# Down product of two chunks as seven block products instead of eight, with streamed weight blocks

### What does this kernel compute?

```python
def _weight_quant(w):
    scale = 1.0 / jnp.clip(jnp.mean(jnp.abs(w)), 1e-05)
    wq = jnp.clip(jnp.round(w * scale), -1.0, 1.0) / scale
    return w + jax.lax.stop_gradient(wq - w)

def _act_quant(x):
    scale = 127.0 / jnp.clip(jnp.max(jnp.abs(x), axis=-1, keepdims=True), 1e-05)
    xq = jnp.clip(jnp.round(x * scale), -128.0, 127.0) / scale
    return x + jax.lax.stop_gradient(xq - x)

def _bitlinear(x, w):
    return jnp.einsum('bsi,oi->bso', _act_quant(x), _weight_quant(w))
...
x = _layernorm(x + attention(x, W_q, W_k, W_v, W_o), axis=-1)
gate = jax.nn.silu(_bitlinear(x, w_gate))
up = _bitlinear(x, w_up)
x = _layernorm(x + _bitlinear(gate * up, w_down), axis=-1)
```

### What was edited?

Two chunks (256 rows) are taken together. Their rounded h is cut into four blocks A11, A12 (first chunk), A21, A22 (second chunk) of 128 x 2048, the ternary down matrix into four blocks of 2048 x 512, and the four output blocks come from seven block products of 16 matmuls each. Five of the products need a sum or difference of two A blocks, made by VectorE; five need one of two weight blocks, made by GpSimd when the weights are made ternary. All seven weight blocks lie in HBM and are streamed through three SBUF buffers of 1 MB, every pair of chunks anew. The products are put between the gate and up pieces of the next two chunks. The down units are now the first 32 of the 96, through three buffers of two units. Three products are copied out of PSUM by ScalarE and put together with the rest by VectorE and GpSimd.

```diff
 def unit_of(u):
-    if u < 64:
-        return u // 8 % 2, u % 8, u // 16
-    return 2, u - 64, 0
+    if u < 32:
+        return 2, u % 2 * 16 + u // 2, 0
+    v = u - 32
+    return v // 8 % 2, v % 8, v // 16
...
+PLACE = [6, 1, 0, 4, 5, 3, 2]
+DBANK = [3, 3, 2, 0, 2, 0, 1]
+SUM_OF = {0: 0, 3: 1, 4: 2, 5: 3, 6: 4}
+PRODUCT_OF_SUM = [0, 3, 4, 5, 6]
+def products_behind(c, p):
+    if c < 2:
+        return []
+    m = c // 2 - 1
+    if c % 2 == 0:
+        return {0: [(m, 0)], 1: [(m, 1)], 3: [(m, 2)], 5: [(m, 3)]}.get(p, [])
+    if c == NC - 1:
+        return {0: [(m, 4)], 7: [(m, 5), (m, 6)]}.get(p, [])
+    return {0: [(m, 4)], 2: [(m, 5)], 4: [(m, 6)]}.get(p, [])
 
...
-    w8_hbm = nc.dram_tensor("w8_hbm", [128, 32 * D], FP8, kind="Internal").ap()
+    w8_hbm = nc.dram_tensor("w8_hbm", [128, 7 * 16 * 512], FP8, kind="Internal").ap()
...
+    NTU = 3
+    NS1 = 5
+    NWB = 3
+    NSU = 4
...
-        wds = E2(nc.sbuf_tensor("wds", [128, 32 * D], FP8))
+        wb = [E2(nc.sbuf_tensor(f"wb{i}", [128, 16 * 512], FP8)) for i in range(NWB)]
+        s1x += [E2(nc.sbuf_tensor("s1x4", [C, D], F32))]
+        asum = [E2(nc.sbuf_tensor(f"asum{i}", [128, 16 * 128], BF16)) for i in range(NSU)]
+        scp += [E2(nc.sbuf_tensor(f"scp{i}", [C, 512], F32)) for i in range(1, 3)]
...
-        pd = [E2(nc.psum_tensor(f"pd{i}", [128, 512], F32)) for i in range(2)]
+        pd = [E2(nc.psum_tensor(f"pd{i}", [128, 512], F32)) for i in range(4)]
...
+        w8tu = [wus[:, 16384 + k * 4608:16384 + k * 4608 + 2048] for k in range(NTU)]
+        w8ab = [wus[:, 16384 + k * 4608 + 2048:16384 + (k + 1) * 4608] for k in range(NTU)]
...
             def w8_stores(i):
+                out = w8_hbm.rearrange("p (s k c) -> p s k c", s=7, k=16)
                 for u in quants_at(i):
-                    if u >= 64:
-                        ws, wn = unit_done(u)
-                        e.wait_ge(ws, wn)
-                        eng.dma_start(out=w8_hbm[:, (u - 64) * D:(u - 63) * D],
-                                      in_=p0w8[u % 2][:]).then_inc(d_w8[u % 2], 16)
+                    if u < 32 and u % 2 == 1:
+                        k = u // 2
+                        e.wait_ge(p_w8, 3 * k + 3)
+                        eng.dma_start(out=out[:, 0:5, k, :],
+                                      in_=w8ab[k % NTU].rearrange("p (s c) -> p s c", s=5)
+                                      ).then_inc(d_w8[k % NTU], 16)
+                        eng.dma_start(out=out[:, 5:7, k, :],
+                                      in_=w8tu[k % NTU].rearrange("p (s c) -> p s c", s=4)[:, 0:4:3, :]
+                                      ).then_inc(d_w8[k % NTU], 16)
...
+            def h_T(c):
+                if c >= 2:
+                    e.wait_ge(t_m, 7 * (c // 2 - 1) + 2 + c % 2)
+                    e.wait_ge(v_su, 5 * (c // 2))
+                for j in range(4):
+                    e.wait_ge(v_q2, 4 * c + j + 1)
+                    eng.dma_start(out=hqT[c % 2][:, j * 1024:(j + 1) * 1024].rearrange(
+                        "p (b t) -> p b t", b=8),
+                        in_=hq[:, j * 1024:(j + 1) * 1024], transpose=True
+                    ).then_inc(d_hT[j], 16)
...
+                        tile_sums(u // 2)
+            def tile_sums(k):
+                for u in (2 * k, 2 * k + 1):
+                    ws, wn = unit_done(u)
+                    e.wait_ge(ws, wn)
+                e.wait_ge(d_w8[k % NTU], 32 * (k // NTU))
+                tu, ab = w8tu[k % NTU], w8ab[k % NTU]
+                eng.tensor_tensor(ab[:, 0:1024], tu[:, 1024:2048], tu[:, 0:1024], ALU.subtract,
+                                  saturate=False).then_inc(p_w8, 1)
+                half = tu.rearrange("p (b c) -> p b c", b=4)
+                eng.tensor_tensor(ab[:, 1024:2048].rearrange("p (b c) -> p b c", b=2),
+                                  half[:, 0:4:2, :], half[:, 1:4:2, :], ALU.add,
+                                  saturate=False).then_inc(p_w8, 1)
+                eng.tensor_tensor(ab[:, 2048:2560], tu[:, 0:512], tu[:, 1536:2048], ALU.add,
+                                  saturate=False).then_inc(p_w8, 1)
...
+            def wb_load(n):
+                if n >= 7 * 16:
+                    return
+                if n >= NWB:
+                    e.wait_ge(t_m, n - NWB + 1)
+                eng.dma_start(out=wb[n % NWB][:],
+                              in_=w8_hbm[:, PLACE[n % 7] * 8192:(PLACE[n % 7] + 1) * 8192]
+                              ).then_inc(d_wb[n % NWB], 16)
+            def rsqrt2(c):
                 e.wait_ge(v_ag2, c + 1)
-                e.wait_ge(v_y, c - 1)
+                e.wait_ge(v_y, c)
                 eng.tensor_scalar(rstd2[:, 0:1], bnmvb[:, 1:2], 1e-5, None, ALU.add
                                   ).then_inc(p_rs, 1)
                 e.wait_ge(p_rs, 2 * c + 1)
                 eng.tensor_tensor(rstd2[:, 1:2], rstd2[:, 0:1], CNHALF, ALU.pow
                                   ).then_inc(p_rs, 1)
+            wait_first_part(e)
+            for n in range(NWB):
+                wb_load(n)
+            for m in range(16):
+                wb_load(7 * m + NWB)
+                wb_load(7 * m + 1 + NWB)
+                wb_load(7 * m + 2 + NWB)
+                e.wait_ge(s_cp, 3 * m + 2)
+                eng.tensor_tensor(scp[1][:], scp[1][:], scp[0][:], ALU.add).then_inc(p_ef, 1)
+                wb_load(7 * m + 3 + NWB)
+                e.wait_ge(s_cp, 3 * m + 3)
+                e.wait_ge(p_ef, 2 * m + 1)
+                eng.tensor_tensor(scp[2][:], scp[2][:], scp[1][:], ALU.add).then_inc(p_ef, 1)
+                wb_load(7 * m + 4 + NWB)
+                wb_load(7 * m + 5 + NWB)
+                wb_load(7 * m + 6 + NWB)
+                rsqrt2(2 * m)
+                rsqrt2(2 * m + 1)
...
+            def product(m, k):
+                n = 7 * m + k
+                bank = pd[DBANK[k]]
+                if m == 0 and k == 0:
+                    e.wait_ge(v_r1, 64)
+                    e.wait_ge(s_D, 62)
+                    e.wait_ge(s_S, 62)
+                if k == 0:
+                    e.wait_ge(v_dn, 8 * (m - 1) + 4)
+                elif k == 1:
+                    e.wait_ge(s_cp, 3 * m + 1)
+                elif k == 2:
+                    e.wait_ge(v_dn, 8 * (m - 1) + 3)
+                elif k == 3:
+                    e.wait_ge(v_dn, 8 * (m - 1) + 5)
+                elif k == 4:
+                    e.wait_ge(s_cp, 3 * m + 2)
+                elif k == 5:
+                    e.wait_ge(s_cp, 3 * m + 3)
+                else:
+                    e.wait_ge(v_dn, 8 * (m - 1) + 7)
+                if k in SUM_OF:
+                    q = 5 * m + SUM_OF[k]
+                    e.wait_ge(v_su, q + 1)
+                    rows = asum[q % NSU][:]
+                else:
+                    rows = hqT[k - 1][:, (k - 1) * 2048:k * 2048]
+                    for j in (2 * (k - 1), 2 * (k - 1) + 1):
+                        e.wait_ge(d_hT[j], 16 * (2 * m + k))
+                e.wait_ge(d_wb[n % NWB], 16 * (n // NWB + 1))
+                for kt in range(16):
+                    mm = eng.matmul(bank[:], rows[:, kt * 128:(kt + 1) * 128],
+                                    wb[n % NWB][:, kt * 512:(kt + 1) * 512],
+                                    start=(kt == 0 and k not in (1, 4, 5)), stop=(kt == 15),
+                                    skip_group_check=True)
+                mm.then_inc(t_m, 1)
...
                 for p in range(4 if c == 0 else 0, 8):
                     gate_up(c, p)
-                if c > 0:
-                    down(c - 1)
-            down(NC - 1)
+                    for m, k in products_behind(c, p):
+                        product(m, k)
+            for k in range(7):
+                product(15, k)
...
+            def row_sum(m, j):
+                q = 5 * m + j
+                for i in range(4):
+                    e.wait_ge(d_hT[i], 16 * (2 * m + (1 if j == 0 else 2)))
+                if q >= NSU:
+                    o = q - NSU
+                    e.wait_ge(t_m, 7 * (o // 5) + PRODUCT_OF_SUM[o % 5] + 1)
+                a11, a12 = hqT[0][:, 0:2048], hqT[0][:, 2048:4096]
+                a21, a22 = hqT[1][:, 0:2048], hqT[1][:, 2048:4096]
+                out = asum[q % NSU][:]
+                if j == 0:
+                    ins = eng.scalar_tensor_tensor(out, a11, -1.0, a12, ALU.mult, ALU.subtract)
+                elif j == 1:
+                    ins = eng.tensor_tensor(out, a11, a22, ALU.add)
+                elif j == 2:
+                    ins = eng.tensor_tensor(out, a21, a22, ALU.add)
+                elif j == 3:
+                    ins = eng.tensor_tensor(out, a12, a22, ALU.subtract)
+                else:
+                    ins = eng.tensor_tensor(out, a21, a11, ALU.subtract)
+                ins.then_inc(v_su, 1)
+            def into(c, dh, src, col):
+                sl = slice(dh * 512, (dh + 1) * 512)
```

(151 more changed lines are left out.)

68 lines of the change are left out of this document (27 added, 41 removed).

### Where does the old version spend its time?

One profiled execution on the slowest core, in us unless ns is written; L12 is line 12 of the kernel. 1 busy time (PEld: TensorE's weight loads), 2 busy tenths in 40 slices (PEclk: granted clock), 3 DMA queues, 4 the chain that ended last, 5 costly groups with the idle time before them and its releaser, 6 DMA issues.

```text
span 2084.4 us, 39569 instructions; the slowest of 8 cores (2059.5 to 2084.4 us)
## 1 busy us (share of the span) xinstructions
PE 1970.3 (95%) x15330; PEld 1077.2 (52%) x15330; DVE 1084.4 (52%) x1604; ACT 815.2 (39%) x1037; POOL 155.9 (7%) x300
## 2 busy tenths in 40 slices
PE   3699999999998789999999999999999999999998
PEld 3477777677766434444444444444444444444443
DVE  0266565777866555444544454445444544454443
ACT  1366666676765433232223222322232223222221
POOL 2011121222211100000000000000000000000000
PEclk9899999999998899999999999999999999999999
DMA  9987996778776534223222222221232123212311
GB/s 132 253 226 238 269 260 179 202 199 224 206 206 206 170 118 110 50 56 68 56 51 59 64 56 51 64 67 48 51 71 62 46 51 76 56 46 51 76 36 51
DMA packets 240791, 237.61 MB, mean 114 GB/s; under 512 B 174432, under 2 KB 203232, under 8 KB 236000
## 3 DMA queue, kind: packets, MB, share of 16 engines
q0 software_dynamic: 47744, 117.45, 22.9%
q1 hardware_dynamic: 192864, 117.64, 21.5%
HBM read 172.13 MB, written 37.75 MB: 101 GB/s over the span
## 4 chain that ended last, share of the span: by engine, by line
PE 86%; DMA 6%; DVE 3%; issue 2%; ACT 2%; another core or an unknown queue 1%; POOL 0%; DVEq 0%; POOLq 0%; SPq 0%; ACTq 0%
PE pd L630 21%; PE pg L618 21%; PE pu L618 21%; PE pb L477 9%; PE pb L490 4%; PE pb L591 3%; DMA wk_sb<-wk 2%; PE pb L524 1%; DMA w_hbm<-p0w 1%; PE pb L618 1%; DMA xTb<-xT 1%; PE pb L567 1%; DMA p0in<-wg 1%; DVE p0w L712 1%
## 5 line engine op out<-in xcount | busy, mean ns | idle before, releaser
L992 ACT ACTIVATE ht<-pg,cons,xsc 128x512 f32<-128x512 f32 x252 | 195.7, 777 | 791.2 <-PE pg L618 791.2
L618 PE MATMUL pg<-wgs,xqT 128*128 128x512 fp8e4 x2016 | 476.2, 379 | 3.3 <-ACT ht L992 1.7
L618 PE MATMUL pu<-wus,xqT 128*128 128x512 fp8e4 x2016 | 476.2, 379 | 0.0
L795 DVE SCALAR_TENSOR_TENSOR ht<-pu,xsc,ht 128x512 f32<-128x512 f32 x252 | 189.1, 751 | 546.5 <-PE pu L618 546.1
L630 PE MATMUL pd<-wds,hqT 128*128 128x512 fp8e4 x2048 | 447.1, 379 | 0.0
L630 PEld LDWEIGHTS pd<-wds,hqT 128*128 128x128 bf16 x2048 | 200.4, 98 | 241.6
L618 PEld LDWEIGHTS pg<-wgs,xqT 128*128 128x128 bf16 x2016 | 197.1, 98 | 241.7 <-issue 4.6
L618 PEld LDWEIGHTS pu<-wus,xqT 128*128 128x128 bf16 x2016 | 197.2, 98 | 237.9
L999 ACT ACTIVATE ht<-ht,cons,hsc 128x1024 f32<-128x1024 f32 x128 | 148.4, 1230 | 130.2 <-DVE hsc L814 130.2
L477 PE MATMUL pb<-xTb,wq_sb 128*128 128x128 bf16 x2048 | 131.1, 229 | 49.2 <-DMA wq_sb<-wq 25.9
L800 DVE TENSOR_REDUCE amp<-ht 128x1 f32<-128x1024 f32 x128 | 156.1, 1220 | 13.7 <-DVE ht L795 0.9
(11 more groups left out here) (103 smaller groups left out, 1595.0 us busy)
## 6 DMA issues: line engine op xcount, KB each, us to landing
x_c<-x SPq DMA_DIRECT2D x32, 512.0 KB, 7.2
s_hbm<-x_c SPq DMA_DIRECT2D x32, 512.0 KB, 6.4
p0in<-wg POOLq DMA_DIRECT2D x32, 512.0 KB, 7.3
p0in<-wu POOLq DMA_DIRECT2D x32, 512.0 KB, 6.4
p0in<-wd POOLq DMA_DIRECT2D x32, 512.0 KB, 5.3
s1x<-s_hbm SPq DMA_DIRECT2D x32, 512.0 KB, 3.3
y<-r2t SPq DMA_DIRECT2D x32, 512.0 KB, 3.0
wgs<-wg POOLq DMA_DIRECT2D x12, 1024.0 KB, 15.4
```

Of the source, the lines that this page charges most:

```text
L618: mm = eng.matmul(ps[:], xqT[c % 2][:, ic * 128:(ic + 1) * 128], ws[:, co:co + 512], start=(ic == 0), stop=(ic == 7))
L795: eng.scalar_tensor_tensor(hsl, up[:], xsc[:, 2 * (c % 4) + 1:2 * (c % 4) + 2], hsl, ALU.mult, ALU.mult).then_inc(v_h, 1)
L992: eng.activation(ht[c % 2][:, p * 512:(p + 1) * 512], gate[:], AF.Silu, bias=CZERO, scale=xsc[:, 2 * (c % 4):2 * (c % 4) + 1]).then_inc(s_ ...
```

### How long did it take before?

| | us |
|---|---|
| median of 3 runs | 2081.03 (2077.28 to 2081.13) |
| the profiled execution's own time | 2085.99 |
| its span, slowest core (fastest) | 2084.4 (2059.5) |
| TensorE busy | 1970.3 (95%) |
| VectorE busy | 1084.4 (52%) |
| ScalarE busy | 815.2 (39%) |
| GpSimd busy | 155.9 (7%) |
| stretch 850 to 1250: TensorE, VectorE, ScalarE busy | 400.00, 190.94, 116.34 |

### What did the forecast say?

TensorE was taken to bound the second half. The sum was 2081 - 55 (products) + 13 (end) - 10 (first half) + 2 (small stalls) = 2031 us, range 2004 to 2056.

### Faster or slower?

Change in run time: +2.2%.

The kernel became slower: 2121.57 us median of 4 runs (2120.54 to 2141.81) against 2080.66 us before. The ratio is 1.0223, 95% interval [1.0161, 1.0285]; 2031 us had been forecast. Executions in which a whole die ran at a lower clock stand in the medians but not in the ratios. The kernel before was timed again beside the experiments, at 2078.15 us beside the first four and 2082.99 us beside the last two; their ratios are to these.

The account below looks back on a forecast made before the run.

Parts of the forecast that it names:

- Fewer matmuls are worth 55 us: Second half, TensorE: 112 matmuls replace 128, so each of 16 pairs loses a 3.47 us block, 55 us in all.
- What is added should mostly hide: Second half: VectorE's added 14 us on 38 fits a 79 us pair; transposes are issued before the row sums need them.
- 2 us for small stalls: Whole kernel: an allowance of 2 us lost, added in the forecast's sum.
- 93 GB/s added to 58: Second half, DMA: streamed blocks, 7 x 1.05 MB in 79 us, add 93 GB/s to the 58 there before.
- Row sums at 2.3 us each: VectorE, each pair: five 2048-wide row sums at about 2.3 us, with four small adds 14 us.
- The first half gains 10 us: First half: earlier, better buffered down-tile stores gain, GpSimd sums delay loads and the norm's rsqrt; net 10 us gained, badly known.
- way to the other side: GpSimd sums of 6 us or more per tile pair cost 50 us, blocks late 1 us a product: about 2105 us; slower 0.03.
- The end costs 13 us: After the last up matmul: nine products and two block waits make the end 49 us instead of 36.5, 13 us lost.
- The late block: Last pair, fourth product: GpSimd issues its block about 22 us after the last up matmul; waited for about 5 us.

Follow-up runs that it names:

- the first four: Against the changed kernel: tile sums cut to 8 columns 2095.29 us; also GpSimd kept busy 2132.06; streamed blocks cut to 64 KB 2081.45; last pair's loads earlier 2134.77.
- the last two: Against the changed kernel: 64 KB blocks plus earlier first row sum, ratio 0.9926; those plus 8-column sums and the last pair's loads earlier, 2037.0 us.

### Why was the prediction wrong?

The forecast was 2031 us: 55 us gained by the seven products, 10 in the first half, 13 lost at the end, 2 in stalls. The kernel took 2121.6 us.

**The main cause.** The down weights, which lay in SBUF, became a stream of 1 MB blocks, and that stream delays the DMA transposes of the rounded h on which row sums and products wait. With each later block cut to 64 KB and nothing else changed the kernel took 2081.45 us instead of 2121.57: 40 us (35 in the mean of the eight cores' spans). The second cause, nearly as large, is the sums of weight tiles on GpSimd in the first half: with 8 columns of each made instead of 1024 or 512 it took 2095.29 us, 26 us less (29 in the mean of the spans). The two together are more than the 55 us that the products save. A third, of some 17 us, is a row sum that stood ahead of the rounding in each pair.

**Fewer matmuls are worth 55 us: right.** With the sums and the stream left out, the first row sum of a pair made earlier and the last loads reordered, the kernel took 2037.0 us, 0.9788 of the kernel before, and 30 chunks in the middle took 1181.4 us instead of 1233.1 on every core: 51.7 us for 15 blocks of 3.45 us.

**"What is added should mostly hide", with 2 us for small stalls: wrong, the largest miss.** In the 30 chunks of the middle the change gained 11 us instead of 50. The forecast set the end of the transposes' issue (11 us after the last matmul) against the first row sum that needs them (17 us after) and took 6 us of room as enough. It left out that a landing takes longer under load (in the kernel before it was 3.3 us at the median), and treated the stream as an average, 93 GB/s added to 58. But the buffer of a block is freed by the product whose end falls together with the first transpose, in every pair. The transposes then took 8 to 11 us to issue instead of 5.3 and landed in 7.2 us at the median and up to 23.1 us, and TensorE waited 12.7 to 33.7 us a core for them. In nearly all pairs the room just held, with waits of 0 to 2.2 us; 8.1 to 13.3 us of the waits fell on one pair, the same on every core, and 2.7 to 7.9 us on the last. In 27 us around that worst case (1160 to 1187 us) the shares of the two DMA queues add up to more than the engines' whole time, yet only 3.5 MB moved: the transposes' queue held 81.8% of their time for 1.38 MB in 4304 packets, the blocks' queue 37.3% for 2.10 MB in 288 (some 0.3 KB a packet against 7). The warning stood in the kernel before: four transposes and a store held 68.9% of the DMA engines' time over 10 us for 1.57 MB. So bytes per second did not show what was scarce. The Trainium skill, DMA: Bandwidth & Descriptors, section "Queues, rings and completion order", says that each DMA engine takes turns between its queues packet by packet; by that rule a small transpose packet would wait for a large block packet. The trace agrees as far as both queues have packets under way in the same time, by that sum of shares, but no run here isolates the turns. Why that one pair is so much worse stays open.

**Row sums at 2.3 us each: too high, and still one hurt by its place.** Four of the five took 1.2 us and the scalar-tensor-tensor one 2.29 us. The latter stood between the seventh and the eighth multiplication and delayed row maximum, scale, rounding and ScalarE's copy of the first product; TensorE waited about 1 us in each pair, which the forecast's 2 us for stalls did not hold. With the streamed blocks cut, moving that row sum to after the fifth piece took the pair from 80.6 to 79.43 us, the 30 chunks in the middle from 1198.2 to 1181.4 us and the kernel from a ratio of 1.0017 to 0.9926. I had checked VectorE's load, 52 of 79 us, but not what stood ahead of the rounding.

**The first half gains 10 us: wrong, it lost 24 (27 in the mean of the eight cores).** The gain itself was there. ScalarE's scaling of x for chunk 1 marks the end of the first half; with the sums cut to 8 columns it came at 739.8 us in the mean of the eight cores, against 749.5 before, so 9.7 us earlier (whether the waits for stores gave it, no run isolates). What failed is that the sums had been given no price of their own: with them in full the mark came at 776.1 us, 36 us later. They took 2.1, 2.2 and 1.5 us, 5.7 us for each of 16 pairs of tiles, near the 6 us or more that the forecast named only as a way to the other side. VectorE's two ternary operations rose from 752 and 1285 ns to 1186 and 2658 ns while they ran, 39.9 us over the 22 units of chunks 13 to 19, which took 39.3 us longer. The Trainium skill, SBUF — State Buffer, section "SBUF: two separate sides", says that the port pair which VectorE and GpSimd share is locked for a whole instruction by the one that starts first, and that the other stands still. This case's trace agrees as to the standstill: a 1.29 us operation took 6.19 us, across three sums of 5.1 us together. It does not bear out the order, as the record of that operation begins 0.08 us ahead of the first sum's. Yet the collision isn't the only way. With GpSimd held for about 6.6 us by one-column operations instead, VectorE ran at full speed and waited 50.4 us for loads issued late, and the kernel took 2132.06 us. GpSimd was both the adder and the issuer of the loads, and its time was on the path in either role. How the cost splits between the two can't be read from these runs.

**The end costs 13 us: right in kind, too small.** 65 us passed after the last up matmul, not 49 (36.5 before), so it cost 28. The late block was found where it had been predicted: issued 25 us in (22 forecast), waited for 6.7 us. What was missing is the delay of the last transposes (a wait of 4.5 us), a granted clock of 0.81 in the last 79 us where the last 44 us before had 0.93 (a product took 5.78 us after that wait, against 3.6), and a longer run from the last product's end to the kernel's: 16.0 us instead of 8.7. Issuing the two late blocks sooner did not help: the blocks then ran among the last transposes and TensorE waited 13.8 to 25.4 us a core for those, and the kernel took 2134.77 us.

The forecast's strongest way to the other side, 2105 us, had the right two suspects, sums near 6 us and late data in the second half, but it was given a chance of 3%. It supposed the blocks themselves to be late; in fact they landed in 6.3 us at the median and only one or two on a core were waited for.

### What carries over to other kernels?

When an operand moves from SBUF to a stream, lay the issue times of the loads beside the issue times of the short transfers that the next step waits for, and leave room for the landing time under load, not that of a quiet moment. An idle engine is no free place for work if it issues the loads, or if a neighbour slows while it runs: count its time between two load issues. A saving in TensorE's work comes out only if the few microseconds after the last matmul of each chunk (maximum, scale, round, transpose) stay clear.

### What did the runs show of the hardware that was not expected?

- GpSimd additions of fp8 tiles took 2.1 to 2.2 us at the mean for 128x1024, and 1.08 to 2.08 us, 1.45 at the mean, for 128x512; while they ran a VectorE operation of 1.29 us took up to 6.66 us.
- Bfloat16 tensor-tensor sums of 128x2048 on VectorE took 1.2 us, the scalar-tensor-tensor form of the same size 2.29 us. Two of the 1.2 us sums took 2.5 us, both while a GpSimd addition of 1.27 us ran.
- Four transposes of 128x1024 took 5.3 us to issue and 3.3 us to land at the median where no load ran beside them; with 1 MB blocks in flight beside them mostly 8 to 11 us to issue and 7.2 us to land, and up to 26.13 us to issue and 29.7 us to land.
- Without any load beside them four transposes and a 512 KB store took 68.9% of the 16 DMA engines' time over 10 us, at 158 GB/s.
